# Cross-attention in fp32r parts: queries, turned output and gather reordered, and four unread matmuls added in each batch

**Profile.** One profiled execution on the slowest core, in us unless ns is written; L12 is line 12 of the kernel. 1 busy time (PEld: TensorE's weight loads), 2 busy tenths in 40 slices (PEclk: granted clock), 3 DMA queues, 4 the chain that ended last, 5 costly groups with the idle time before them and its releaser, 6 DMA issues.

```text
span 1646.2 us, 24636 instructions
## 1 busy us (share of the span) xinstructions
PE 1573.4 (96%) x10294; PEld 1274.2 (77%) x10294; DVE 804.5 (49%) x1623; ACT 622.1 (38%) x1314; POOL 2.8 (0%) x12
## 2 busy tenths in 40 slices
PE   6999899999999989999999998999999999999999
PEld 4763589999875368998987536899898744898998
DVE  5675345344466443544446635344444781544533
ACT  1427623233232752332333284233233257332322
POOL 0000000000000000000000000000000000000000
PEclk9998999999988999999998799999999999999999
DMA  6530011120242001122024200113104510021101
GB/s 225 186 126 21 2 49 66 52 106 25 97 168 99 1 6 54 61 77 78 33 93 175 88 1 6 53 62 119 44 25 146 173 37 1 19 88 46 65 17 41
DMA packets 46648, 116.47 MB, mean 71 GB/s; under 512 B 3645, under 2 KB 5301, under 8 KB 45003
## 3 DMA queue, kind: packets, MB, share of 16 engines
q1 hardware_dynamic: 37036, 93.91, 16.1%
q10 hardware_dynamic: 9503, 21.00, 3.2%
HBM read 76.53 MB, written 38.37 MB: 70 GB/s over the span
## 4 chain that ended last, share of the span: by engine, by line
PE 82%; ACT 8%; DVE 7%; issue 3%; DMA 0%; SPq 0%; ACTq 0%
PE ps_w L489 41%; PE ps_s L489 17%; PE ps_t L489 15%; PE ps_t L499 9%; DVE unit_max L1231 4%; ACT work L1057 4%; DVE ot L1408 1%; ACT work L1027 1%; ACT ot L1089 1%; ACT work L961 1%; DMA y_all<-in_L_xattn_Wv_ca_dram 0%; PE ps_s L499 0%; DVE qt_l L1252 0%; PE ps_w L499 0%; DVE xt_l L1317 0%
## 5 line engine op out<-in xcount | busy, mean ns | idle before, releaser
L489 PE MATMUL ps_w<-wo_h,ot 128*128 128x320 f32 x1280 | 332.4, 325 | 0.9 <-DVE ot L1408 0.9
L1231 DVE TENSOR_REDUCE unit_max<-ps_s 128x1 f32<-128x512 f32 x384 | 239.3, 683 | 60.0 <-PE ps_s L489 58.3
L489 PEld LDWEIGHTS ps_w<-wo_h,ot 128*128 128x128 f32 x1280 | 224.3, 190 | 4.0 <-DVE ot L1408 2.0
L489 PE MATMUL ps_w<-wo_l,ot 128*128 128x320 f32 x640 | 198.6, 310 | 0.0
L1027 ACT ACTIVATE work<-ps_s,neg_max 128x150 f32<-128x150 f32 x512 | 161.0, 399 | 39.0 <-DVE neg_max L1290 38.4
L489 PEld LDWEIGHTS ps_w<-v_all,work 120*128 120x128 f32 x1280 | 169.0, 190 | 6.4 <-issue 6.1
L489 PE MATMUL ps_w<-v_all,work 120*128 120x162 f32 (+1 forms) x1280 | 171.3, 288 | 0.0
L499 PE MATMUL ps_t<-ident,work 128*120 128x128 f32 (+1 forms) x960 | 141.7, 279 | 14.6 <-DVE ot L1408 13.6
L1018 ACT ACTIVATE work<-ps_t 120x512 f32<-120x512 f32 (+1 forms) x128 | 62.8, 490 | 244.0 <-PE ps_t L499 244.0
L489 PE MATMUL ps_s<-keys_h,qt_h 128*128 128x300 f32 (+1 forms) x448 | 134.5, 300 | 0.6
L1286 DVE TENSOR_REDUCE neg_max<-ps_s 128x6 f32<-128x900 f32 x64 | 70.1, 1096 | 128.6 <-PE ps_s L489 128.6
(11 more groups left out here) (157 smaller groups left out, 2298.5 us busy)
## 6 DMA issues: line engine op xcount, KB each, us to landing
xc<-in_x_dram SPq DMA_DIRECT2D x32, 1280.0 KB, 6.6
out_dram<-work ACTq DMA_DIRECT2D x64, 320.0 KB, 2.2
xt_all<-work SPq DMA_DIRECT2D x60, 256.0 KB, 2.2
xt_l<-xt_all SPq DMA_DIRECT2D x12, 1280.0 KB, 5.5
y_all<-in_L_xattn_Wk_dram SPq DMA_DIRECT2D x4, 960.0 KB
y_all<-in_L_xattn_Wv_dram SPq DMA_DIRECT2D x4, 960.0 KB
pick<-in_pick_dram SPq DMA_DIRECT2D x16, 194.0 KB
xc<-in_L_xattn_Wq_dram SPq DMA_DIRECT2D x1, 1600.0 KB, 10.5
```

The lines of the kernel that those rows point to most:

```text
L489: return nc.tensor.matmul(out, lhs, rhs, start=start, stop=stop, skip_group_check=True)
L1231: v.tensor_reduce(unit_max[:, a, n, q:q + 1], bank, AX_X, ALU.max).then_inc(max_free, 1)
```

**Old kernel.**

- median of 3 runs: 1641.85 us (1640.3 to 1646.43)
- the profiled execution: time, span: 1647.98 us, 1646.2 us
- TensorE busy: 1573.4 us, 96%
- TensorE weight loads: 1274.2 us, 77%
- VectorE busy: 804.5 us, 49%
- ScalarE busy: 622.1 us, 38%
- mean granted clock of TensorE: 0.965
- TensorE waiting for VectorE's L1408 ahead of transposes into `ps_t`: 13.6 us in 8 waits, longest 3.2 us

**Computes.**

```python
def _mha(q, k, v, heads=8):
    ...
    scores = jnp.einsum('bhqd,bhkd->bhqk', qh, kh) * d ** (-0.5)
    probs = jax.nn.softmax(scores, axis=-1)
    out = jnp.einsum('bhqk,bhkd->bhqd', probs, vh)
...
residual = hidden_states
enc, ca = encoder_hidden_states[:, :150, :], encoder_hidden_states[:, 150:, :]
hs = _mha(hidden_states @ Wq, enc @ Wk, enc @ Wv)
ca_q1 = jnp.einsum('btc,th->bch', ca, Wq_ca)             # 384 rows
indices = np.linspace(0, 383, 2048).astype(np.int64)
ca_hs1 = _mha(ca_q1[:, indices, :], residual, residual)
ca_hs2 = _mha(ca_hs1 @ Wq, ca @ Wk_ca, ca @ Wv_ca)
out = (hs + ca_hs2) @ Wout + b_out + residual
```

**Patch.** The first chunk's queries are filled in by another list, in two places ahead of the products, and VectorE takes their low parts behind all maxima of a chunk. In the first tile of a batch `turn_o` stands behind the first bank of the scores of tile 2, and the low part of the turned output ahead of `maximum(2)` and two x steps. The gather reads fp32r operands: the weights are split into a high and a low part once, `pick` is copied once to a tensor in DRAM and loaded from there, and one copy a chunk takes the product out. Four matmuls into bank `T_BANK` of `ps_s`, which nobody reads, follow `scores(0, 0)`.

```diff
-UNITS_BEFORE_SPLIT, UNITS_BEFORE_LOW = 12, 15
-Q0_FILL = [0] * 8 + [4, 4, 4, 3, 0, 4, 4, 4, 3, 0, 2, 2, 2]
+UNITS_BEFORE_SPLIT = 12
+Q0_FILL = [0] * 8 + [4, 4, 3, 2, 2, 3, 3, 3, 3, 3, 3, 3, 3]
+Q0_ENDS = (12, 17)
+UNREAD = 4
...
-        p2_rep = sb("p2_rep", [WIN, CHUNKS, 3, HT])
-        p2_chunk = sb("p2_chunk", [WIN, 3 * HT])
-        pick = sb("pick", [WIN, CHUNK])
+        p2_parts = sb("p2_parts", [WIN, CHUNKS, 3, HT], F32R)
+        pick = sb("pick", [WIN, CHUNK], F32R)
+        pick_all = nc.dram_tensor("pick_all", (CHUNKS, WIN, CHUNK), F32, kind="Internal").ap()
...
# SyncE and ScalarE
-                sp.dma_start(pick[:, :], c_pick[0]).then_inc(pick_in, 16)
+                sp.wait_ge(pick_out, 16)
+                sp.dma_start(pick[:, :].bitcast(F32), pick_all[0]).then_inc(pick_in, 16)
+            act.dma_start(pick_all, c_pick).then_inc(pick_out, 16)
...
# TensorE
                         if r == 0 and j == 3:
-                            pe.wait_ge(y_copied, 2 * CHUNKS * (b + 1))
+                            pe.wait_ge(y_copied, 2 * CHUNKS * (b + 1) - 1)
...
+                    if m in Q0_ENDS:
+                        queries0(done, Q0_FILL[m])
                     triple(AFTER_TURNED)
...
                     triple(AFTER_PRODUCTS)
-                    queries0(done, Q0_FILL[m])
+                    if m not in Q0_ENDS:
+                        queries0(done, Q0_FILL[m])
...
-                    pe.wait_ge(p2c_ready, chunk0 + c + 1)
+                    pe.wait_ge(p2_ready, b + 1)
-                    mm(ps_t[0:3 * HT, bank_of(use), :], p2_chunk[:, :], pick[:, :], True, True).then_inc(...)
+                    mm(ps_t[0:3 * HT, bank_of(use), :], p2_parts[:, c, :, :].rearrange("p r n -> p (r n)"), pick[:, :], True,
+                       True).then_inc(...)
...
                 scores(0, 0)
+                for n in range(UNREAD):
+                    mm(ps_s[:, T_BANK, :], wq_h[:, n, 0:P], xt_h[:, n, :], True, True)
...
                     if s == 0:
-                        tile_scores(2)
+                        tile_scores(2, (0,))
+                        turn_o(0)
+                        tile_scores(2, (1, 2))
...
-                    turn_o(s)
+                    if s:
+                        turn_o(s)
...
# ScalarE: x_high(1, 0) and x_high(1, 1) of tile 0 come behind ot_h
...
# VectorE
                     if i < CHUNKS - 1:
-                        unit_maxima(first + UNITS_BEFORE_SPLIT, UNITS_BEFORE_LOW - UNITS_BEFORE_SPLIT)
+                        unit_maxima(first + UNITS_BEFORE_SPLIT, chunk - UNITS_BEFORE_SPLIT)
                         q0_lows(i - 1)
-                        unit_maxima(first + UNITS_BEFORE_LOW, chunk - UNITS_BEFORE_LOW)
...
-                    steps.done(v.tensor_copy(p2_rows[0:3 * HT, c % 2, :], ps_t[0:3 * HT, bank_of(use), :]))
-                    low_rows = slice(2 * HT, 3 * HT)
-                    v.tensor_tensor(p2_rows[low_rows, ...], ps_t[low_rows, ...], p2_rows[low_rows, ...], ALU.subtract)...
+                    v.tensor_copy(p2_rows[0:3 * HT, c % 2, :],
+                                  ps_t[0:3 * HT, bank_of(use), :]).then_inc(t_free[bank_of(use)], 1)
...
-                        for r in range(3):
-                            last = v.tensor_copy(p2_rep[:, :, r, :], p2[:, :, :])
-                        last.then_inc(p2_ready, 1)
+                        v.tensor_copy(p2_parts[:, :, 1, :], p2[:, :, :])
+                        shares.done(v.tensor_copy(p2_parts[:, :, 0, :], p2[:, :, :]))
+                        v.tensor_tensor(p2_parts[:, :, 2, :], p2[:, :, :], p2_parts[:, :, 0, :], ALU.subtract).then_inc(p2_ready, 1)
                         shares.close()
-                        dve.wait_ge(p2_ready, b + 1)
-                        pick_window(0)
-                        maximum(2)
-                    if c + 1 < CHUNKS:
+                    if s and c + 1 < CHUNKS:
                         for kt in X_AT[t]:
                             x_low(c + 1, kt)
                     dve.wait_ge(ot_high, tile0 + s + 1)
                     v.tensor_tensor(ot_l[:, s % 2, :], ps_t_flat[:, 0:HID], ot_h[:, s % 2, :], ALU.subtract).then_inc(ot_low, 1)
+                    if s == 0:
+                        maximum(2)
+                        for kt in X_AT[0]:
+                            x_low(1, kt)
```

**After the run.** New time over old: 0.9688, so faster.

The changed kernel takes 1591.65 us (median of four runs, 1588.19 to 1594.03) against 1641.73 us before (1640.3 to 1646.43): a ratio of 0.9688, 95% interval 0.9662 to 0.9715. The profiled execution took 1591.01 us, its span is 1589.2 us.

A forecast was written before the change was run, and what follows sets the result against it. TensorE, busy for 96% of the span, was taken to bound the kernel. Savings of 17 + 11 + 5 + 1 = 34 us at most, taken as 28 us for what is given back, gave 1614 us, range 1600 to 1630 us.

The forecast's parts named there:

- Queries: First chunk's query matmuls: three more move early and VectorE's order changes; waits under 1 us each, 0 to 2 us saved.
- Turned output: First tile of each batch: TensorE's 3.15 us wait nearly all gone, plus most of 1.7 us clock loss; together about 17 us.
- Unread matmuls: In the 0.98 us wait for the first exponentials: four matmuls nearly free, holding the clock in half the batches, some 5 us.
- Gather: The `pick` product: one fp32r matmul instead of two fp32 ones saves about 0.7 us, x16 = 11 us.
- The rival, a denser queue that draws longer halved stretches: Before each batch's first softmax phase: 12 us more lost, 48 us against 28, ending at 1662 us; chance of slower 0.03.
- The subtraction of 6 us for what would be given back: Waits on VectorE (delayed maximum and x steps) and halved clock elsewhere: 28 us taken instead of 34 us at most.
- the sum of 34 us: Whole kernel: at most 17 + 11 + 5 + 1 us saved by turned output, gather, unread matmuls and queries.

**Why the prediction was right in direction and too small.**

The main cause of the 50 us is that TensorE is granted its upper clock level for nearly all of the span: the mean rose from 0.965 to 0.990, as the time at the lower level fell by some 85 us. If every microsecond had followed the clock, that would be worth 42 of the 57 us between the two profiled spans. The measured price is lower: between two batches with equal instructions, 17.1 us at the lower level cost 6.9 us ahead of the softmax phases (0.40 each), and in them 10.2 us, which came when the unread matmuls were left out, cost 2.9 us (0.28 each). With 34 us fewer in the softmax phases and 51 us fewer elsewhere, the clock is worth about 30 us by these prices, an estimate. The rest is TensorE's removed waits (3.15 us a batch for the turned output), the shorter gather (some 10 us) and VectorE's new order (some 1.6 us a batch). The prediction gave the clock 5 us for the unread matmuls and some 5 us for the turned output, and none for the queries. Going from one kernel to the other in steps, the profiled spans are 1646.2 us before, 1636.6 with the unread matmuls, 1610.1 with the turned output and the gather added, and 1589.2 with the queries edit added: 9.6, 26.5 and 20.9 us. The middle step was predicted at 28 us. In another order the shares differ, as a fall of the clock that leaves one stretch can come back in another, so the figures below do not add up to the whole.

- **Queries: predicted 0 to 2 us, measured some 21 us. This is the step that failed.** The edit is another fill list for the first chunk's query matmuls, and VectorE's low parts behind all maxima of a chunk. It was priced by the waits in TensorE's queue, each under 1 us, and its effect on the granted clock was put at nothing. Alone on the kernel before, this edit took the time from 1650.65 to 1627.91 us (ratio 0.9857, 0.9819 to 0.9896); taken out of the changed kernel, it left 1612.77 us against 1591.65 us, and in the traces the whole of it lies in the stretch from a batch's first transposes to the first scores of its softmax phase (351.4 against 330.0 us over four batches). The old list had two places in a batch with no query matmul of 512 columns. At the second, 6.4 us passed with transposes, narrow products and a triple of units that waited for VectorE, and, with the edit taken out of the changed kernel, the clock fell to its lower level for 13.7 us in every batch; the stretch took 87.8 us with it and 81.3 us in three of four batches of the changed kernel. That the missing wide work matters was tested by putting four unread matmuls of 512 columns into each of those places under the old list: the fall there vanished, a shorter one came 7 us later, and the kernel went from 1612.77 to 1603.47 us with 32 matmuls more. Both halves of the edit have a share: with VectorE's new order and TensorE's old list the kernel took 1599.54 us, with three batches of four still at 0.88 to 0.92 in that stretch. At an equal 17.1 us of lower level, VectorE's order took it from 87.8 to 86.2 us, 1.6 us a batch that are waits and not clock; so the waits too were priced too low. The new list does not rule the fall out: it came in the first batch of the changed kernel, and in three batches without the unread matmuls. Counted over the traces, a fall 59 to 72 us after the start of a batch came in 12 of 12 batches with both engines' old order (3.4 to 13.7 us long), in 4 of 4 with wide work added (3.4 to 6.8 us), in 3 of 4 with VectorE's order new, and in 4 of 12 with the whole edit (10.2 us). The trace before had shown the falls, 0.87 and 0.84 over the whole stretch in two of four batches, but the prediction took a loss of clock there only as a risk and not as something to win back.

- **Turned output: predicted 3 us of wait and 1.3 us of clock in a batch, measured 4.2 to 4.7 us, as far as it was run.** The stretch from the first scores to the first gather took 81.3 us with the queries edit alone and 76.6 us in the changed kernel without unread matmuls, which adds the turned output and the gather to it; with the unread matmuls in place and the old queries the same addition took it from 77.9 us on average to 73.7 us. No run has the turned output alone. The wait of 3.15 us ahead of the next tile's transposes is gone, and VectorE's delayed jobs brought no new wait of that size.

- **Unread matmuls: nearly free, as predicted, but predicted at 5 us and worth about 12 us.** Without them the stretch from the first scores to the first gather went from 73.7 to 76.6 us in each batch, the clock behind them down to 0.50 for 10.2 us, and the kernel from 1591.65 to 1603.64 us. The prediction let the clock hold in half the batches; it held in all four. Its price of 3.5 us a batch came from counting all of (1 - clock) x length, but 10.2 us at the lower level, 5.1 us by that count, cost 2.9 us here. The rest of the 12 us is not theirs directly: the stretch before it went from 81.3 to 85.0 us in three batches though no instruction of it differs. On the kernel before they brought 0.4% (0.9922 to 0.9998).

- **Gather: predicted 0.7 us each and 11 us in all, measured 0.62 us each where the clock is 1.00 in both kernels.** There the time from one gather to the next fell from 65.56 to 64.94 us; 16 of these would be 10 us, an estimate. From the first gather to the end of each batch the time fell by 12.8 us over four batches, with the end of the lower level around the first gather in it (0.66 in five microseconds before). The 1.38 us from which the prediction started were read where the clock was falling; at 1.00 the pair took 1.02 us and the single matmul takes 0.48 us. The gather was not run by itself.

- **The rival, a denser queue that draws longer halved stretches, did not come for the whole change, but it came in parts.** In the first batch the clock of the stretch before the softmax phase went from 0.96 to 0.90 and the stretch from 84.2 to 86.2 us; in the other three it got shorter by 2.8 to 11.8 us. With the queries edit alone the next stretch, up to the first gather, got 7.3 us longer over four batches, at a clock of 0.90.

- **The subtraction of 6 us for what would be given back** was wrong in sign: the whole came out above the sum of 34 us, and the clock paid more instead.

The Trainium skill, page "TensorE: Matmul & The Clock Gate", in "Part 4: PE-mode transpose", says that transposes do not count as busy for the clock in the way other matmuls do. That agrees with the fall among transposes and narrow products while the profile showed TensorE busy for 2.75 and 2.81 of 3 us; no run here separates the transposes from the narrow products and the wait. The same page, under "A second HAM failure mode: psum-queue depth-cycling", says that short idles between groups of matmuls, as banks are cycled, can set the clock swinging. The trace shows something like it for a single wait in a batch: 0.98 us behind the first scores came with a fall to 0.50, and filling it took the fall away.

What stays open: why the lower level came or stayed away in equal instructions. With VectorE's new order and the old list, the stretch took 79.3 us in one batch and 86.2 us in the next. What the traces show to differ ahead of it is when the batch starts and how the clock went before that; no run moved the start by itself. The added wide matmuls also moved what stands behind them by about 1 us, and no run tells that shift from their width.

**What to carry to other kernels.**

Where TensorE bounds a kernel, price an edit of its order by the granted clock of each stretch as well as by its waits: compute (1 - clock) x length for every stretch as the most that can be won there, and look at what stood in the queue where the clock fell. A place that holds only transposes, narrow products and a wait of a microsecond for another engine is worth spreading wide matmuls over, real ones first and unread ones where a bank is free; here 32 unread ones made a kernel 9.3 us faster. Then read from a trace what the lower level costs in that stretch: here 0.28 to 0.40 us for each of its microseconds, and not 0.5.

**What the runs showed of the hardware that was not expected.**

- The clock fell to 0.50 with TensorE busy for 92% and 94% of the stretches around the fall (2.75 and 2.81 of 3 us), so here the busy share did not tell of it.
- Work that nobody reads made the kernel faster twice: 16 matmuls were worth about 12 us in one place, and 32 were worth 9.3 us in another.
- One kernel's time varies with the clock that it is granted: 13 runs of the kernel before went from 1637.18 us at a mean of 0.973 to 1659.06 us at 0.956, and four runs of the changed kernel, at 0.988 to 0.993, stayed within 6 us.
- Where the clock held, the batches became alike: 73.7 us up to the first gather in all four and 231.0 us behind it in the first three, where the kernel before had 78.6 to 80.1 us and 234.0 to 234.6 us.
- Equal instructions took 79.3 us in one batch and 86.2 us in the next, at clocks of 1.00 and 0.90. The 17.1 us at the lower level cost 6.9 us, not the half of them that an engine bound by its clock alone would lose.
